# Border work reordered in a three-layer macaron block: last results ahead of weight sums, the fifth bank copied by ScalarE, attention tiles filled earlier, evictions split 3:1

## What was changed

In the last group of a stage VectorE does the post-work of positions 5 and 6 ahead of the weight sums that stood before it, and the rest of those sums follow in `v_transition`. In the first group of a stage ScalarE copies the bank of position 4 too, into a third `sbuf` buffer; the Sqrt of the layernorm moves from `s_chain` to `s_rsigma`, the variance and the reciprocal behind the slab sums, and the spread of the reciprocal behind position 6, so that the scale is waited for in the second group instead of the first. The end of the hidden result (Silu and product) moves one or two positions later in every M group, with `tmp2` added. In the last QKV group ScalarE and VectorE write the last two heads of the first 512 tokens straight into the attention tiles, and the tiles 0 to 3 are loaded from position 4 on. In the attention ScalarE evicts three of four output banks, VectorE one. The weight loads ahead of the output projection wait for the fourth attention tile. The diff, cut:

```diff
@@ -436,18 +452,33 @@
         def g_qkv(g):
             for G in range(first(QQ), last(QQ) + 1):
                 top, bot = heads(G)
+                if is_last(G):
+
+                    def tile(n, pos):
+                        g.wait_ge(pd, 7 * G + pos + 1)
+                        for lo, hi in ((0, 15), (16, 31), (32, 48)):
+                            g.dma_start(out=atile(n)[:, lo:hi, :], in_=qkvD[n, :, lo:hi, :]
+                                        ).then_inc(atl[n], 16)
+
+                    def second(r, h):
+                        g.dma_start(out=qkvD[4:, :, h, :].rearrange("n p t -> p n t"),
+                                    in_=x4[:, r, 512:].rearrange("p (n t) -> p n t", t=128)
+                                    ).then_inc(qst[r], 16)
+
+                    for i in (0, 1):
+                        g.wait_ge(qst[i], 16 * 23)
+                    tile(0, 4)
+                    tile(1, 5)
+                    g.wait_ge(vp, VP(G, 8))
+                    second(0, top)
+                    second(1, bot)
+                    tile(2, 6)
+                    tile(3, 6)
+                    continue
                 g.wait_ge(vp, VP(G, 8))
                 g.dma_start(out=qkvD[:, :, bot, :].rearrange("n p t -> p n t"),
                             in_=x4[:, 1, :].rearrange("p (n t) -> p n t", t=128)
                             ).then_inc(qst[1], 16)
-                if is_last(G):
-
-                    g.wait_ge(pd, 7 * G + 5)
-                    for i in (0, 1):
-                        g.wait_ge(qst[i], 16 * 23)
-                    for lo, hi in ((0, 15), (16, 31), (32, 48)):
-                        g.dma_start(out=atile(0)[:, lo:hi, :], in_=qkvD[0, :, lo:hi, :]
-                                    ).then_inc(atl[0], 16)
                 g.wait_ge(vp, VP(G, 10))
                 g.dma_start(out=qkvD[:, :, top, :].rearrange("n p t -> p n t"),
...
@@ -459,12 +490,8 @@
         def g_attention(g):
             for i in (0, 1):
                 g.wait_ge(qst[i], 16 * 24)
-            for h in (15, 31):
-                g.dma_start(out=atile(0)[:, h, :], in_=qkvD[0, :, h, :]).then_inc(atl[0], 16)
-            g.wait_ge(pd, 7 * first(OO))
-            for n in range(1, 8):
-                if n >= 4:
-                    g.wait_ge(mvt, 2 * (n - 4) + 2)
+            for n in range(4, 8):
+                g.wait_ge(mvt, 2 * (n - 4) + 2)
                 g.dma_start(out=atile(n), in_=qkvD[n]).then_inc(atl[n % 4], 16)
 
...
@@ -510,13 +537,12 @@
                 load(G, 3)
                 if G == 0:
                     sy.wait_ge(lx[7], 32)
-
                 if index(G) == 0 and PHASE[G] in PM:
                     sy.wait_ge(pm[4], PM[PHASE[G]])
                 if index(G) == 0 and PHASE[G] in (AP, CP):
                     sy.wait_ge(pl[4], PL[PHASE[G]])
                 if index(G) == 0 and PHASE[G] == OO:
-                    sy.wait_ge(msc, 1)
+                    sy.wait_ge(atl[3], 48)
                 if G + 1 < NG:
                     early(G + 1)
 
@@ -536,13 +562,16 @@
             if pos == 0 and G >= 2:
                 t.wait_ge(vp, VP(G - 2, 10))
             if pos in (2, 3):
-                t.wait_ge(sc, 2 * G + pos - 1)
+                t.wait_ge(sc, SCB[G] + pos - 1)
             if pos == 5 and G >= 1:
                 t.wait_ge(vp, VP(G - 1, 7))
             if pos == 6:
-                t.wait_ge(vp, VP(G, 6))
-            if ph in LNN and (index(G), pos) in ((0, 5), (1, 0)):
-                t.wait_ge(arb, 2 * LNN[ph] + 2)
+                if index(G) == 0:
+                    t.wait_ge(sc, SCB[G] + 3)
+                else:
+                    t.wait_ge(vp, VP(G, 6))
+            if ph in LNN and index(G) == 1 and pos < 2:
+                t.wait_ge(arb, 2 * LNN[ph] + pos + 1)
 
         def t_mms(t, G, pos, lo, hi):
...
             row = 32 * th
-            t.matmul(ps[:, {(1, 0): 3, (1, 1): 4, (0, 0): 5, (0, 1): 6}[th, what], :],
+            t.matmul(ps[:, {(1, 0): 3, (1, 1): 4, (0, 0): 5, (0, 1): 3}[th, what], :],
...
@@ -781,9 +809,10 @@
                          scale=2.0 ** -24).then_inc(asg, 1)
 
         def s_rsigma(s, n):
+            s_sigma(s, n)
             s.wait_ge(pch, 4 * n + 4)
             for th in (1, 0):
-                s.activation(rb[:, half(th)], ps[:, 4 if th == 1 else 6, :], AF.Copy
+                s.activation(rb[:, half(th)], ps[:, 4 if th == 1 else 3, :], AF.Copy
                              ).then_inc(arb, 1)
 
...
             s.wait_ge(pch, 2)
             s_mean(s, 0)
-            s_sigma(s, 0)
 
...
             return lnw[:, (1, 0, 3, 2)[n], :]
+
+        def s_silu_end(s, G):
+
+            s.wait_ge(vp, VP(G, 11))
+            if index(G) >= 1:
+                s.wait_ge(vh, mno(G - 1) + 1)
+            s.activation(gb[:, 0, :], tmp[:, :], AF.Silu, bias=b12sb[:, mtile(G):mtile(G) + 1]
+                         ).then_inc(ag, 1)
 
         def s_copy(s, G, n):
...
+            return 1 if pos == 1 else (0 if (pos == 0) == (G % 2 == 0) else 2)
+
         def s_post(s, G, pos):
             kind, ph = KIND[G], PHASE[G]
-            if pos < 2:
+            if pos in (0, 1) or (pos == 4 and index(G) == 0):
                 s.wait_ge(pd, 7 * G + pos + 1)
-                if pos == 0 and G >= 1:
-                    s.wait_ge(vp, VP(G - 1, 11 if KIND[G - 1] == "M" else 10))
-                    if KIND[G - 1] == "M":
-                        s.wait_ge(ag, 2 * mno(G - 1) + 2)
+                if pos == 0 and G >= 1 and index(G - 1) == 0:
+                    s.wait_ge(vp, VP(G - 1, 6))
+                if pos == 0 and G >= 2:
+                    s.wait_ge(vp, VP(G - 2, 11 if KIND[G - 2] == "M" else 10))
                 if pos == 1 and G >= 1:
                     s.wait_ge(vp, VP(G - 1, 9 if KIND[G - 1] == "M" else 8))
-                s.activation(sbuf[:, pos, :], bank(G, ORDER[pos]), AF.Copy).then_inc(sc, 1)
-            if ph in LNN and index(G) == 0 and pos == 2:
+                if pos == 4 and G >= 1:
+                    s.wait_ge(vp, VP(G - 1, 11 if KIND[G - 1] == "M" else 10))
+                s.activation(sbuf[:, scol(G, pos), :], bank(G, ORDER[pos]), AF.Copy
+                             ).then_inc(sc, 1)
+            if ph in LNN and index(G) == 0 and pos == 4:
                 if ph != AM:
                     s.wait_ge(av, 4 * lno(G - 1) + 4)
...
@@ -869,7 +912,9 @@
                 s_rsigma(s, LNN[ph])
             if kind == "M":
                 b1 = b12sb[:, mtile(G):mtile(G) + 1]
-                if pos == 2:
+                if pos == 1 and index(G) >= 1:
+                    s_silu_end(s, G - 1)
+                if pos == 4:
                     if index(G) == 0 and ph == CM:
                         s.wait_ge(xrs[2], 16 * 32)
...
@@ -877,28 +922,29 @@
                     s.wait_ge(vp, VP(G, 3))
                     s.activation(gb[:, 1, :], tmp[:, :], AF.Silu, bias=b1).then_inc(ag, 1)
                 if pos == 4 and is_last(G):
-                    s.wait_ge(vp, VP(G - 1, 12))
+                    s.wait_ge(vh, mno(G - 1) + 1)
                     s.wait_ge(pd, 7 * G + 4)
                     s.activation(slab[4][:, 15, :], x4[:, 0, 0:512], AF.Copy).then_inc(ax, 1)
-                if pos == 6:
-                    s.wait_ge(vp, VP(G, 11))
-                    s.activation(gb[:, 0, :], sbuf[:, 0, :], AF.Silu, bias=b1).then_inc(ag, 1)
+                if pos == 6 and is_last(G):
+                    s_silu_end(s, G)
+            if G == last(QQ) and pos == 6:
+
+                s.wait_ge(pd, 7 * G + 7)
+                s.wait_ge(vp, VP(G, 5))
+                s.activation(plane(31), x4[:, 1, 0:512].rearrange("p (n t) -> p n t", t=128),
+                             AF.Copy).then_inc(axq, 1)
+            early = index(G) == 0
             if ph in (AP, CP):
-                if pos == 0:
-                    if G == first(AP):
-                        s.wait_ge(cb, 1)
-                    s_bias(s, G, 0)
-                if pos == 1:
...
-                if pos == 3:
-                    s_bias(s, G, 2)
-                if pos == 4:
-                    s_bias(s, G, 3)
+                if G == first(AP) and pos == 4:
+                    s.wait_ge(cb, 1)
+                for n, p in enumerate((0, 1, 3, 4)):
+                    if pos == (4 if early else p):
+                        s_bias(s, G, n)
             if has_ln(G):
-                if pos == 2:
+                if pos == (4 if early else 2):
                     s_copy(s, G, 0)
                     s_square(s, G, 0)
-                if pos == 3:
+                if pos == (4 if early else 3):
                     s_copy(s, G, 1)
                     s_square(s, G, 1)
                 if pos == 5:
...
                     s.wait_ge(mav, b + 1)
-                    evict_av(cp, b, 0, sav)
-                    evict_av(cp, b, 1, sav)
+                    for j in (0, 1, 2):
+                        evict_av(cp, b, j, sav)
 
         def f_scalar(s):
...
```

(146 more changed lines are left out.)

2 lines of the change are left out of this document (removed).

## The computation

```python
# x: (4, 2048, 4096) f32; H = 32 heads, KV = 8, D = 128
def ffn(x):                       # w12: (8192, 4096), w3: (4096, 4096)
    x1, x2 = split(x @ w12.T + b12)
    return (silu(x1) * x2) @ w3.T + b3
def attn(h):                      # Wq, Wo: (4096, 4096); Wk, Wv: (4096, 1024)
    q, k, v = h @ Wq, h @ Wk, h @ Wv
    q, k = rope(q), rope(k)       # the angle depends on the position alone
    k, v = repeat(k, 4), repeat(v, 4)          # 8 -> 32 heads
    scores = einsum('bshd,bstd->bsht', q, k) / sqrt(128)   # heads against heads, per token
    return einsum('bsht,bstd->bshd', softmax(scores), v).reshape(B, S, 4096) @ Wo
x = x + 0.5 * ffn(layernorm(x))
x = x + attn(layernorm(x))
x = x + 0.5 * ffn(layernorm(x))
```

## Baseline

| | |
|---|---|
| time, median of 3 runs | 3624.94 us (3622.53 to 3625.16) |
| profiled execution | 3622.98 us |
| its span, slowest core (5) | 3621.4 us; the cores span 3608.4 to 3621.4 us |
| PE busy | 3449.6 us, 95% |
| DVE busy | 2778.1 us, 77% |
| ACT busy | 1076.0 us, 30% |
| mean granted TensorE clock | 0.971 to 0.974 of full |
| DMA | 770.78 MB, mean 213 GB/s |

### Its profile

One profiled execution on the slowest core, in us unless ns is written; L12 is line 12 of the kernel. 1 busy time (PEld: TensorE's weight loads), 2 busy tenths in 40 slices (PEclk: granted clock), 3 DMA queues, 4 the chain that ended last, 5 costly groups with the idle time before them and its releaser, 6 DMA issues.

```text
span 3621.4 us, 47966 instructions; the slowest of 8 cores (3608.4 to 3621.4 us)
## 1 busy us (share of the span) xinstructions
PE 3449.6 (95%) x16360; PEld 1549.1 (43%) x16360; DVE 2778.1 (77%) x2608; ACT 1076.0 (30%) x1188; POOL 411.6 (11%) x731
## 2 busy tenths in 40 slices
PE   5899999998999989999996999989999999989999
PEld 1344444443444434444444344434444444434444
DVE  2877887787878787777777878778788778777776
ACT  4222222221544431221124343322222222223332
POOL 1000000000222210000000222210000000011111
PEclk8999999999999989999995999999999999999999
DMA  8455555557788865555545688874444544477775
GB/s 163 146 198 189 176 182 195 189 175 251 266 265 274 281 229 201 204 195 182 203 182 193 202 265 274 281 259 179 192 167 187 198 186 170 187 261 271 264 250 184
DMA packets 138430, 770.78 MB, mean 213 GB/s; under 512 B 20779, under 2 KB 28976, under 8 KB 65616
## 3 DMA queue, kind: packets, MB, share of 16 engines
q1 hardware_dynamic: 78624, 570.51, 43.6%
q0 software_dynamic: 59568, 197.22, 18.2%
HBM read 681.70 MB, written 94.37 MB: 214 GB/s over the span
## 4 chain that ended last, share of the span: by engine, by line
PE 86%; DVE 5%; DMA 4%; issue 3%; ACT 1%; POOL 0%; DVEq 0%; another core or an unknown queue 0%; SPq 0%; ACTq 0%; POOLq 0%
PE ps L551 85%; DMA wst<-w_t 1%; DMA T<-xT 1%; DVE Y L1004 1%; DVE wcb L985 1%; DMA T<-xp 1%; PE ps L558 1%; DVE T L934 1%; DMA wst<-wk_t 0%; DVE smn L1269 0%; DVE mxb L1258 0%; POOL T L333 0%; DMA xr<-x2T 0%; DVE T L994 0%; DVE sbuf L1136 0%
## 5 line engine op out<-in xcount | busy, mean ns | idle before, releaser
L551 PE MATMUL ps<-T,wcb 128*128 128x512 bf16 x8704 | 1939.1, 383 | 49.6 <-ACT sbuf L863 27.3
L985 DVE TENSOR_TENSOR wcb<-wst 128x2048 bf16<-128x2048 f32 x680 | 1550.0, 2284 | 32.3 <-DMA wst<-w_t 27.0
L551 PE MATMUL ps<-Y,wcb 128*128 128x512 bf16 x6528 | 1439.0, 380 | 25.0 <-DVE sbuf L1105 20.5
L551 PEld LDWEIGHTS ps<-T,wcb 128*128 128x128 bf16 x8704 | 851.2, 99 | 1101.6 <-issue 107.2
L551 PEld LDWEIGHTS ps<-Y,wcb 128*128 128x128 bf16 x6528 | 639.9, 98 | 802.8 <-issue 38.3
L765 ACT ACTIVATE wcb<-wst 128x2048 bf16<-128x2048 f32 x272 | 509.6, 1896 | 23.1 <-PE ps L551 23.1
L863 ACT ACTIVATE sbuf<-ps 128x512 f32<-128x512 f32 x272 | 161.4, 594 | 885.1 <-PE ps L551 876.8
L1105 DVE TENSOR_TENSOR sbuf<-sbuf,ps 128x512 f32<-128x512 f32 x136 | 93.6, 688 | 281.4 <-PE ps L551 281.4
L1092 DVE TENSOR_TENSOR sbuf<-sbuf,ps 128x512 f32<-128x512 f32 x136 | 93.6, 688 | 231.4 <-PE ps L551 231.4
L885 ACT ACTIVATE gb<-sbuf,b12sb 128x512 bf16<-128x512 f32 x64 | 46.2, 722 | 678.8 <-DVE sbuf L1139 678.8
L843 ACT ACTIVATE lnw<-xr 128x512 bf16<-128x512 f32 x120 | 75.1, 626 | 360.7 <-DVE xr L1151 197.2
(11 more groups left out here) (102 smaller groups left out, 1375.6 us busy)
## 6 DMA issues: line engine op xcount, KB each, us to landing
wst<-w_t SPq DMA_DIRECT2D x384, 1024.0 KB, 9.9
wst<-wq_t SPq DMA_DIRECT2D x64, 1024.0 KB, 8.5
wst<-wo_t SPq DMA_DIRECT2D x64, 1024.0 KB, 11.9
xr<-xT POOLq DMA_DIRECT2D x64, 256.0 KB, 5.1
x1T<-xr POOLq DMA_DIRECT2D x64, 256.0 KB, 6.5
wst<-wk_t SPq DMA_DIRECT2D x16, 1024.0 KB, 8.4
wst<-wv_t SPq DMA_DIRECT2D x16, 1024.0 KB, 8.7
xr<-x1T POOLq DMA_DIRECT2D x64, 256.0 KB, 4.7
```

The lines of the kernel that those rows point to most:

```text
L551: mm = t.matmul(bank(G, k), wcb[:, q % RING, c, :], slab[k][:, c, :], start=(c == 0 and pos in (0, 1, 4, 5)), stop=(c == 15), skip_group_c ...
L985: v.tensor_tensor(wcb[:, q % RING], wblk(G, i0), wblk(G, i1), op).then_inc(cd, 1)
```

## On the chip

New time over old: 0.9887, so faster.

The changed kernel takes 3584.49 us against 3625.01 us, a ratio of 0.9887 (95% interval 0.987 to 0.9905): 40.5 us faster. The profiled execution took 3581.13 us, with spans of 3572.0 to 3579.6 us and a mean granted clock of 0.977 to 0.980. In some executions of every kernel here the cores of one die ran at a lower granted clock and took longer by up to several hundred us; times without further note are those of the other executions.

A forecast was written before the change was run, and what follows sets the result against it. TensorE was taken as the bound, with VectorE's work setting the pace at borders, start and attention. Gains 14 + 9 + 16 + 12 - 6 + 10 + 9 = 64 us, less 13, gave 51 net: 3574 us, range 3554 to 3600.

The forecast's parts named there:

- That TensorE is the bound and only borders, start and attention move: Whole kernel: TensorE hardly waits in the steady stretches, so the change acts only at stage borders, start and attention.
- The turned order, 14 us for the last hidden results and 9 for the plane sums: Stage borders: VectorE's post-work ahead of weight sums removes most of 16.4 us of waits (14), and 9 of 13.7.
- 16 us for ScalarE's copies, by moving the Sqrt: First group of a stage: bank copies no longer stand behind the Sqrt, gaining 16 of 27.3 us of waits.
- 12 us for the fifth bank, less 6 for the scale: Copied bank and earlier sums gain 12 of 20.5 us; waiting for reciprocal and spread before the second group costs 6.
- 10 us for the early tiles: Attention start: last heads written in place and tiles loaded early gain 10 of the 12.8 us wait.
- 9 us for the evictions: Attention loop: one VectorE eviction less saves 0.6 us in each of 13 full steps, with the tail 9 us.
- 13 us given back to transfers: Borders: the same bytes must come in less time and the next group's weights are waited for, costing 13 us.

## Looking back

### Why the forecast of the total held and some of its steps did not

The main cause: the kernel became 40.5 us faster (3625.0 to 3584.5) because TensorE no longer stands behind VectorE's late work in the first group of a stage (at the borders the addition of the fifth bank, at the start also the variance and the Sqrt ahead of ScalarE's copies), and because the attention loop lost an eviction on VectorE and its first tiles come earlier. With the fifth bank given back to VectorE, and scale and Sqrt put back in the first group, the start was 7.0 us longer, three of the borders 4.7, 4.9 and 5.6 us longer, and the time 3602.1 us. That accounts for all that those three borders had gained (4.4, 4.5 and 5.6 us) and for most of the start's 10.2. The Sqrt put back alone made the start 7.6 us longer and no border. The attention gave 13.5, of which the third eviction moved to ScalarE is 7.9.

**That TensorE is the bound and only borders, start and attention move: right.** The stretches between took 2639.7 us before and after.

**The turned order, 14 us for the last hidden results and 9 for the plane sums: wrong.** With that order put back in the last groups, TensorE waited 11.9 us again for the last hidden results, and yet no border that ran at the full clock was more than 1.5 us longer in the median, and the attention got 2.6 us shorter. The wait of 9.1 us at the first border to a projection was real and went, but VectorE's next work, weight sums and slab sums, then waits 4.0 and 2.5 us for transfers, its first addition in the new group comes at the same moment as before, and the plane sums with it. TensorE now waits 5.18 us for those in the second group and loses another 2.6 us at the lower clock. A wait was counted as a gain without asking what the waited-for engine does next.

**16 us for ScalarE's copies, by moving the Sqrt: wrong at the borders.** With the Sqrt early again TensorE waited 8.1 us for the copies at the border to QKV, and the border was 0.8 us shorter all the same: the wait had changed places with one for the slab sums. Only the start, +7.6 us, needed the move. In that kernel the variance at the start stayed behind two slab sums, so the 7.6 may be more than the old place cost.

**12 us for the fifth bank, less 6 for the scale: mis-sized.** Undone together with the Sqrt, they cost 7.0 + 4.7 + 4.9 + 5.6 - 0.7 = 21.5 us, the last term at the first border to a projection. The 7.0 at the start are no more than the early Sqrt costs alone: TensorE waited 6.7 us for the copies there and not for the fifth bank. What the fifth bank gave there, for which TensorE stood 8.8 us before the change, is not separated. The rest is 14.5 us at the borders alone, where the forecast had 6 net with the start. At the second border to a projection, which has no layernorm, the 5.6 us are the fifth bank's alone; at the other two its share and the scale's are not separated. The copy by ScalarE removes the dependence of TensorE's seventh product on VectorE, which has to finish its slab sums first.

**10 us for the early tiles: nearly right, but for the order.** The wait for the tile fell from 12.8 to 2.6 us, but the border gained only 13.5 - 7.9 = 5.6 us by everything else. With the weight sums put back ahead of the last results it gains 8.2 by it. The wait had been used by VectorE for weight sums. Behind the change they stand between the first scores and the first softmax:

```profile
1888.93 6.69 DVE L1032 TENSOR_TENSOR wcb<-wst 128x2048 bf16<-128x2048 f32 x3
1895.53 0.68 DVE L1317 TENSOR_REDUCE mxb<-ps_s 128x16 f32<-128x512 f32 x1
```

The first maximum now comes 5.6 us after the first score matmuls (1889.89), before the change 1.4 us after them (1916.47 to 1917.83). One of the three sums is there through the turned order: the 2.6 us that this order costs here.

**9 us for the evictions: right in mechanism, 7.9 measured.** The step went from 4.55 to 3.94 us, and TensorE now waits 0.6 us a step for ScalarE's third eviction.

**13 us given back to transfers: not borne out.** Two thirds of the plane loads left out saved 22.9 us behind the change and 22.5 us before it; the change is worth 40 us either way. The transfers set part of the borders' length before as after. At the border to QKV, whose 275 GB/s the forecast cited as those of a projection border, they may have taken back some 5 us, and at the first border the difference went the other way, by 4.1.

**That the total came within 10.5 us of 3574 is in part luck.** The Sqrt, the fifth bank and the scale were put at 16 + 12 - 6 = 22 us and gave 21.5 together, at other places. The order was put at 23 and gave 1.5 + 0.9 - 0.2 - 2.6 = -0.4. Tiles and evictions were put at 19 and gave 8.2 + 7.9. These sum to 37.2 of the 39.4 us of the spans. Without the 13 us for transfers, which were taken off for another reason, the forecast would have been 3561 us, 23.5 too low, and the order's 23 us would be nearly all of that error.

What the turned order does buy, in this kernel, is the clock. Without it the kernel took 3606.6 us, and 3607.6 us or more in each of seven executions with the evictions undone too, where those explain 8 us. In these eight executions 40 of 64 cores spanned some 20 to 30 us more than the rest, at a mean granted clock of 0.968 to 0.972; in six executions of the change, of the change with the planes cut and of the change with the Sqrt early, none of 48 did, and with the fifth bank undone but the order turned 2 of 56. On ten of the twelve cores read in two profiled executions the stretch behind the first border ran at a granted clock of 0.81 to 0.82. What starts this is open: two cores of one execution had the same waits for the last hidden result (5.5 and 8.3 us, against 6.0 and 8.1) and no fall, and the kernel before had a longer one in its profile, 9.1 us, and none. Nor is it the order's alone: two executions of the kernel before, of 3646.9 and 3650.7 us, had cores at 0.960 to 0.967.

### What to carry to other kernels

A wait at a stage border is worth what the chain behind it gives back, not its length: follow the engine that is waited for to its next wait, and ask whether its first work for the new stage moves. Break the dependence of the busy engine on the late one (another engine empties the bank, the scale is applied a group later), rather than reorder the late engine's queue. Idle time of one engine can be another's useful time: before a wait is removed, look at who works in it.

### What the runs showed of the hardware that was not expected

TensorE's granted clock fell to 0.81 to 0.82 for 120 us and more while it was busy all the time: 462 matmuls in 120 us instead of 546, and 16 matmuls of 512 columns in 4.38 us instead of 3.62. This lies between its two levels of 1.2 and 2.4 GHz. It began within a border, after waits of TensorE of about 6 to 9 us, and ended while TensorE was busy without a break: on one core the clock was 0.81 to 0.83 from 925 to 1050 us and 1.00 from there to 1110. Between two cores of one execution it made 24 us (3600.3 against 3576.0 us), and about 33 us on two cores in another. The same level can last much longer: with the order put back, core 0 ran at 0.81 from 150 to 840 us of a profiled execution.

The Trainium skill, "TensorE: Matmul & The Clock Gate", under "Seeing it yourself", states a peak-current limiter that takes "the whole die to K/N = 13/16" once a third core of a die does dense matmuls. The level agrees with the 0.81 here. The rest does not: all eight cores did dense matmuls for most of the span at a mean of 0.977 to 0.980 behind the change, and in one execution cores 2 and 3 had the low clock while cores 0 and 1 of the same die had none. Here the measurement decides.
